# Two transformer layers on window strips: first layer's probabilities times v in front of the second layer's last score products

**Profiler page.** The page is one execution under the profiler, slowest core; times in us unless marked ns, Lnnn a source line. Parts: engine busy times, 40 slices in busy tenths (PEclk is TensorE's granted clock), DMA queues, the critical chain, the costliest instruction groups (busy, mean ns, idle before and its releaser), DMA issues.

```text
span 847.5 us, 35919 instructions; the slowest of 8 cores (842.5 to 847.5 us)
## 1 busy us (share of the span) xinstructions
PE 835.0 (99%) x13459; PEld 748.1 (88%) x13459; DVE 675.7 (80%) x2433; ACT 632.1 (75%) x1292; POOL 697.5 (82%) x804
## 2 busy tenths in 40 slices
PE   9999999999999999999999999999999999999998
PEld 5568899999999999999989999998999999988866
DVE  5648888888898888888878888898888889877752
ACT  3456777888877787887777888777788887777654
POOL 6467989898888988888888888888888888878841
PEclk9999999999999999999999999999999999999999
DMA  4101111111111111111111111111111111111000
GB/s 114 28 26 34 39 47 41 39 38 41 41 43 49 40 46 38 38 40 41 47 45 43 40 35 41 41 44 49 40 40 40 40 40 34 41 41 32 24 24 16
DMA packets 69762, 34.37 MB, mean 41 GB/s; under 512 B 55830, under 2 KB 69272, under 8 KB 69592
## 3 DMA queue, kind: packets, MB, share of 16 engines
q1 hardware_dynamic: 69592, 32.07, 15.2%
HBM read 6.36 MB, written 4.82 MB: 13 GB/s over the span
## 4 chain that ended last, share of the span: by engine, by line
PE 93%; DMA 1%; issue 1%; DVE 1%; SPq 1%; POOL 1%; ACT 0%; DVEq 0%; POOLq 0%
PE ps L491 21%; PE ps L678 15%; PE ps L611 12%; PE ps L574 9%; PE ps L508 6%; PE ps L511 6%; PE ps L509 6%; PE ps L551 6%; PE ps L642 5%; PE ps L486 4%; PE ps L690 2%; DMA kM<-kT 1%; SPq L392 1%; PE ps L448 1%; PE ps L428 0%
## 5 line engine op out<-in xcount | busy, mean ns | idle before, releaser
L1268 POOL TENSOR_TENSOR shifted<-shifted,negmax 113x392 f32<-113x392 f32 x256 | 211.0, 841 | 39.3 <-DVE negmax L1064 36.5
L835 ACT ACTIVATE probs<-shifted 113x392 f32<-113x392 f32 x256 | 129.2, 523 | 76.3 <-POOL shifted L1268 76.3
L843 ACT ACTIVATE probsT<-ps 98x392 f32<-98x392 f32 x256 | 123.1, 496 | 60.1 <-PE ps L491 59.8
L1053 DVE TENSOR_TENSOR shifted<-ps,table 113x392 f32<-113x392 f32 x256 | 134.6, 556 | 30.0 <-PE ps L574 30.0
L491 PE MATMUL ps<-ident,probs 113*98 113x113 f32 x1024 | 138.2, 262 | 1.3 <-DVE shifted L1053 1.3
L1064 DVE TENSOR_REDUCE negmax<-shifted 113x8 f32<-113x392 f32 x256 | 135.5, 550 | 1.1
L611 PEld LDWEIGHTS ps<-vM,probsT 98*49 98x49 f32 x4096 | 101.8, 125 | 20.0 <-issue 9.4
L491 PEld LDWEIGHTS ps<-ident,probs 113*98 113x98 f32 x1024 | 102.3, 127 | 17.3 <-issue 8.9
L611 PE MATMUL ps<-vM,probsT 98*49 98x18 f32 (+1 forms) x4096 | 112.1, 201 | 1.4 <-ACT probsT L843 1.4
L864 ACT ACTIVATE hid<-ps,bfc 128x392 f32<-128x392 f32 x192 | 104.1, 588 | 2.7 <-PE ps L511 1.3
L1260 POOL TENSOR_TENSOR hid_sq<-hid 128x392 f32<-128x392 f32 x96 | 77.9, 839 | 25.6 <-ACT hid L864 25.4
(11 more groups left out here) (111 smaller groups left out, 1916.2 us busy)
## 6 DMA issues: line engine op xcount, KB each, us to landing
kM<-kT SPq DMA_DIRECT2D x64, 85.8 KB
vM<-vA SPq DMA_DIRECT2D x128, 41.3 KB
vM<-vA SPq DMA_DIRECT2D x128, 38.3 KB
x_in<-in_x SPq DMA_DIRECT2D x32, 147.0 KB
kM<-kT SPq DMA_DIRECT2D x128, 36.8 KB
out_y<-y_out SPq DMA_DIRECT2D x32, 147.0 KB
tab<-in_tab SPq DMA_DIRECT2D x1, 392.0 KB, 4.9
par<-in_par SPq DMA_DIRECT2D x2, 152.5 KB, 5.8
```

What stands on the lines that cost most here:

```text
L835: act.activation(probs[:, buf, :], shifted[0:SP, buf, :], ACT.Exp).then_inc(s_ex[L], 1)
L843: act.activation(probsT[:, unit_buffer(L, u), :, :, :], free(ps[bank_of[f"T{L}{u}"]][0:PT, 0:1], (SP, 4), (64, 2), (1, TOK)), ACT.Copy).th ...
L1053: dve.tensor_tensor(shifted[0:SP, unit_buffer(L, u), :], ps[bank_of[f"sc{L}{u}"]][0:SP, 0:UNIT_COLS], table_of(x, L, u), ALU.add).then_inc ...
L1268: pool.tensor_tensor(s, s, free(negmax[:, buf, 0:1], (1, 8), (0, TOK)), ALU.add).then_inc(s_sh[L], 1)
```

**Timings so far.**

- median of 3 runs: 850.7 us (848.75 to 850.95)
- span of the profiled execution (slowest of 8 cores): 847.5 us
- spans of the 8 cores: 842.5 to 847.5 us
- mean granted TensorE clock: 0.998 to 1.000 of full speed
- busy: VectorE, ScalarE, GpSimd: 675.7, 632.1, 697.5 us (80%, 75%, 82%)
- share of the chain that ended last, on TensorE: 93%

**Task.**

```python
# layer 0 (layer 1 is the same without the norm between fc1 and fc2)
h = windows(roll(ln(x), -3))                       # 49 tokens each
q, k, v = split(h @ qkv_w + qkv_b)
attn = softmax(scale * q @ k.T + rel_bias + mask)  # 49 x 49 for each window and head
x = x + roll(unwindow((attn @ v) @ proj_w + proj_b), 3)
m = ln(gelu(ln(x) @ fc1_w + fc1_b))
x = x + m @ fc2_w + fc2_b
```

**Change tried.** On TensorE the two calls of `attend(s2, 0, ...)` move in front of the second halves of the second layer's score products, so that they stand right behind `square_sums` of the pass before. On VectorE `normalise(s2, 0)` moves in front of the bias additions of units 3 and 4. The list of banks is put in the new order; no use gets another bank.

```diff
-        BANKS = [("sc15", 4, 3), ("sc13", 4, 5), ("sc14", 4, 2), ("o0", 2, 7), ("T10", 4, 0), ("k0", 1, 1),
+        BANKS = [("o0", 2, 7), ("sc15", 4, 3), ("sc13", 4, 5), ("sc14", 4, 2), ("T10", 4, 0), ("k0", 1, 1),
                  ("q0", 1, 5), ("T11", 4, 2), ("T12", 4, 1), ("oT0", 2, 0), ("o1", 4, 6), ("v0", 1, 3),
...
             def body(i):
                 s0, s1, s2, s3, s4, s5 = Strip(i, 0), Strip(i, 1), Strip(i, 2), Strip(i, 3), Strip(i, 4), Strip(i, 5)
+                attend(s2, 0, 0)
+                attend(s2, 0, 1)
                 scores(s4, 1, (3, 4, 5), (0,))
                 scores(s4, 1, (3, 4, 5), (1,))
-                attend(s2, 0, 0)
-                attend(s2, 0, 1)
                 probs_turn(s4, 1, 0)
                 k(s1, 0)
                 q(s1, 0)
...
                 third_stats(s3)
+                normalise(s2, 0)
                 bias_add(s4, 1, 3)
                 bias_add(s4, 1, 4)
-                normalise(s2, 0)
                 row_max(s4, 1, 3)
```

**Forecast.** TensorE was taken to bound the kernel; a delay of 0.2 to 0.28 us in each of about 29 strips, 6 to 8 us, with nothing gained elsewhere, gave 857.3 us, range 850.6 to 860.5 us.

**Outcome.** New time over old: 1.0098, so slower.

| | before | after |
|---|---|---|
| median, us | 849.83 (848.01 to 851.34; six runs) | 858.55 (854.75 to 860.31; five runs) |
| span of the profiled execution, us | 847.5 | 858.5 |
| mean span of the 8 cores in that execution, us | 845.1 | 853.7 |

The ratio is 1.0098, 95% interval 1.0075 to 1.0122: the change makes the kernel slower by about 8 us.

The account below looks back on a forecast made before the run.

Parts of the forecast that it names:

- TensorE bounds the kernel: Whole kernel: TensorE is busy for 835.0 of 847.5 us, without a gap in a settled strip.
- the earlier normalised output gains nothing: Products with v end near 410.8 instead of 411.6 us, but nobody on TensorE waited for the normalised output.
- the first bias addition would end late for q: On VectorE, behind normalise, it ends near 412.58 us; PSUM bank 5 comes free 0.2, perhaps 0.28 us late.
- scores and products with v together last as long in either order: On TensorE, 32 first-layer products with v and 24 score products swap places, with their total duration unchanged.
- a way to the other side: New TensorE neighbours load weights with less loss, winning back 0.2 us; time about 850.5 us; chance within 0.3%: 0.17.
- the strip loses what q's weight load is late: TensorE at q of the first layer: each strip is late by 0.2 to 0.28 us.
- nothing later gains or loses: Behind the bias additions: row maxima start when they did before, so later work changes by nothing.
- the wait that was foreseen: TensorE's wait at q for PSUM bank 5: 0.2 to 0.28 us in about 29 strips, 6 to 8 us.

**Why the prediction was nearly right.**

The main cause of the measured outcome: moving normalise ahead of VectorE's bias additions of units 3 and 4 makes the addition that empties PSUM bank 5 too late for q of the first layer, so TensorE, which was the bound, waits in 26 strips for 9.3 us at q's weight load, and each settled strip goes from 24.39 to 24.58 us. The time rose from 849.8 to 858.6 us (ratio 1.0098, 1.0075 to 1.0122); 857.3 us had been predicted.

- That TensorE bounds the kernel and that the earlier normalised output gains nothing: right. Nobody waited for it before, and nothing became shorter behind it.
- That the first bias addition would end late for q: right, and well sized. Counted from the start of the square sums, q's weights loaded at 3.00 us before and at 3.26 after; 0.2 to 0.28 us had been predicted, with some 0.08 us for the way of the semaphore, which took 0.06 here (443.64 to 443.70). TensorE waited in 26 strips; 29 had been predicted.
- That scores and products with v together last as long in either order: right for the two by themselves (0.82 and 0.87 us from the start of one to what follows it, before and after), but not for the seam ahead of them. Behind the start of the square sums the scores began at 0.52 us, while the second of the products now begins at 0.43 (the first at 0.34, ahead of the last square sum). This saves 0.10 us a strip, 2.8 us in all. The prediction had named as a way to the other side that the new neighbours win 0.2 us back; they win half of that. Why this seam costs less is open.
- That the strip loses what q's weight load is late: this was mis-sized. The sum came near, 0.19 us a strip against 0.2 to 0.28, but from other terms. From k to q 0.19 us are lost (of 0.35 us of wait, 0.17 were the lead of the load over its matmul) and from q to the next transposition 0.09 more, because behind a wait the weight loads no longer run ahead of the matmuls (in after q's load and its matmul both start at 443.70; before they started at 412.38 and 412.55); the 0.10 us of the neighbours go off again. The Trainium skill, TensorE: Matmul & The Clock Gate, section "Architectural detail: the array is 16× 32×32, not 1× 128×128", says that TensorE's queue pulls weight loads ahead of matmuls in flight; the 0.17 us ahead before, and 0 behind the wait, agree.
- That nothing later gains or loses, because the row maxima start when they did: this step missed. The steps around q and the new neighbours come to 4.6 of the 8.6 us in the traces (mean of the cores). The others are waits for the landing of v (+1.0 us), the rest of the strips, for the most part landings of k (+1.3), the last strip and the end (+1.2) and the start (+0.5). The products with v lost 1.0 us of reserve against their DMA, which the prediction had not looked at. Why k was waited for longer than before (2.8 us against 1.5) stays open: two other kernels with the new order on TensorE have 1.5.

So it is in part luck that 857.3 us lies so near: the wait that was foreseen gave less than the 6 to 8 us it was put at, and terms that were put at nothing made up for it.

Three kernels tell the parts apart. With VectorE's old order put back and TensorE's new one kept, q's wait was gone (k to q 0.60 us, as before), but the time was still 855.1 us: the scores of units 3 to 5 end later, VectorE idles 0.25 us for them in each strip, and this reached TensorE at another bank (0.10 us a strip, as much as the new neighbours save) and in three strips behind GpSimd (3.5 us). So the new order on TensorE is not free either; in the change, normalise fills that idle time, and pays with q's wait. With VectorE's new order alone the time was 872.4 us, with 0.53 us more from k to q. With normalise between the two additions it was 864.1 us, and the wait moved from q to the transposition that takes the next bank.

**What to carry to other kernels.**

Before an instruction is moved ahead on an engine that has no gap there, look up what the instructions it overtakes set free, and who takes it next: here a reader of PSUM lost 0.75 us, its bank's next user had about 0.5 us of reserve, and the difference came out on the engine that bounds. Where two engines are both without gaps, an order that is put back on one of them alone does not put the time back. A product that is moved forward also needs its inputs that much earlier: look at the reserve of their DMAs, in the worst strip (here 0.23 us) and not in the usual one (2.04 us).

**What the runs showed of the hardware that was not expected.**

- With VectorE's old order put back into the change, a VectorE addition on 98x4 elements took 4.16 us instead of 0.17, on all 8 cores in the same three strips, when it began 0.19 us behind the start of five GpSimd instructions that followed each other without a gap (230.70 to 235.02 us), and it ended with the last of them. In the same three strips of the kernel before it also began behind the first of the five, 0.51 us behind its start, and took 0.47 us: GpSimd paused there for about 0.05 us. With the pause the addition waited for one GpSimd instruction, without it for five. The Trainium skill, SBUF — State Buffer, section "Who interferes with whom", says that VectorE and GpSimd share a pair of ports, that a tensor_scalar of VectorE can need it, and that whoever comes first holds it while the other fully blocks; the trace agrees in that VectorE, which came second, stood still, and here it was held for five instructions on end.
- The order of two groups of small matmuls behind a third changed their time: from the start of the square sums to the end of both it is 2.12 us with the products with v first, 2.22 with the scores first. The 0.10 us lie at the seam with the square sums alone: their last one starts at 0.39 us in either order, and what follows it at 0.43 or at 0.52. The cause is open.
